# A four-stage sequence kernel: the state kernel built from 16 steps of 32, two tail norms with tokens on partitions, one sum of the spectrum on GpSimd

## The edit

Four things, with new orders of the lists of every engine.

1. The state kernel. A time step is now 32 times q plus r, with q from 0 to 15 and r from 0 to 31 (before: 128 times q plus r, q from 0 to 3). The exponents are 4 GpSimd instructions of 128x512 instead of 16. ScalarE takes two exponentials from each, one for the 32 short steps and one with scale -32 for the 16 long ones. The coefficients are made on GpSimd. Each of the 64 slices loads 128x32 weights and moves 32 columns, and its result takes a 32x32 block of the bank. 16 DMAs then place the blocks of KTM as KTD, from which the bands are cut, and the bands follow their first two stages ahead of the last layer's MLP scaling on VectorE.
2. The norm ahead of the state block: the input product takes the stream itself, the variance is a product with one moving column, and the scale (one number for each token) is applied where the bias is added, with tokens on partitions.
3. The last norm: the centring product gives tokens on partitions, VectorE takes its statistics, and scale and sum with the stream are one instruction. The stream (X3C) is turned earlier, by `last_turn` and `last_copy`.
4. The imaginary sum of the spectrum is done on GpSimd beside the real one on VectorE.

```diff
             def exponents(c):
                 if c == 0:
                     pool.wait_ge(s["la"], 1)
-                tt(E2[:, c * SEQ:(c + 1) * SEQ].rearrange("p (i r) -> p i r", i=4),
-                   LA[:, 4 * c:4 * c + 4].unsqueeze(2).broadcast_to([P, 4, P]),
-                   IOTA.unsqueeze(1).broadcast_to([P, 4, P]), ALU.mult).then_inc(s["e2_arg"], 1)
+                tt(E2[:, c * SEQ:(c + 1) * SEQ].rearrange("p (i r) -> p i r", r=SHORT),
+                   LA[:, 16 * c:16 * c + 16].unsqueeze(2).broadcast_to([P, 16, SHORT]),
+                   IOTA[:, 0:SHORT].unsqueeze(1).broadcast_to([P, 16, SHORT]), ALU.mult).then_inc(s["e2_arg"], 1)
+
+            def coefficients(g):
...
+                tt(CE1[:, :].rearrange("p (i m g d) -> p i m g d", m=4, g=2, d=4)[:, :, :, g],
+                   E1[:, :].rearrange("p (i d m) -> p i m d", m=4, d=4),
+                   CDM[:, g * PAIRS:(g + 1) * PAIRS].unsqueeze(2).unsqueeze(3).broadcast_to([P, PAIRS, 4, 4]),
+                   ALU.mult).then_inc(s["ce1"], 1)
...
             def powers(c):
                 act.wait_ge(s["e2_arg"], c + 1)
                 e = E2[:, c * SEQ:(c + 1) * SEQ]
+                activation(E1[:, 16 * LONG * c:16 * LONG * (c + 1)].rearrange("p (i q) -> p i q", q=LONG),
+                           e.rearrange("p (i r) -> p i r", r=SHORT)[:, :, 0:LONG], ACT.Exp, scale=-float(SHORT)).then_inc(s["e1"], 1)
+                act.wait_ge(s["e1"], c + 1)
                 activation(e, e, ACT.Exp, scale=-1.0).then_inc(s["e2"], 1)
...
             def kernel_slice(i):
                 if i == 0:
-                    pe.wait_ge(s["ce1"], 1)
-                pe.wait_ge(s["e2"], i // 4 + 1)
-                mm(pKERNEL[:, i * 8:i * 8 + 8], tile(E2, i), CE1[:, i * 8:i * 8 + 8]).then_inc(s["k_ps"], 1)
+                    pe.wait_ge(s["ce1"], 2)
+                pe.wait_ge(s["e2"], i // 16 + 1)
+                o = pKERNEL[i % 4 * SHORT:(i % 4 + 1) * SHORT, i // 4 * SHORT:(i // 4 + 1) * SHORT]
+                pair = slice(i * SHORT, (i + 1) * SHORT)
+                mm(o, E2[:, pair], CE1[:, pair]).then_inc(s["k_ps"], 1)
...
+            sp.wait_ge(s["ktm"], 1)
+            for m in range(4):
+                for c in range(4):
+                    sp.dma_start(KTD[m * SHORT:(m + 1) * SHORT, c * P:(c + 1) * P],
+                                 KTM[c * SHORT:(c + 1) * SHORT, m * P:(m + 1) * P]).then_inc(s["ktd"], 16)
...
             def kernel_offset():
-                dve.wait_ge(s["ktm"], 1)
-                tt(KTM[0:1, 0:P], KTM[0:1, 0:P], DP[0:1, :], ALU.add).then_inc(s["kd"], 1)
+                dve.wait_ge(s["ktd"], 16 * 16)
+                o = KTD[0:1, :].rearrange("p (a d g i) -> p d g i a", a=4, d=4, g=2)[:, 0]
+                tt(o, o, DP[0:1, :].rearrange("p (g i a) -> p g i a", g=2, a=4), ALU.add).then_inc(s["kd"], 1)
...
             def tail_variance(k, h):
                 pe.wait_ge(s["t_sq"], norm(k, h))
+                if k == STATES_IN:
+                    for n, j in enumerate(tiles_of(h)):
+                        last = mm(A[h][:, n:n + 1], tile(SQ[k % 2], j), MEAN[:, 0:1])
+                    last.then_inc(s["t_var"], 1)
+                    return
...
             def project_in(h):
-                pe.wait_ge(s["xn3"], h + 1)
+                pe.wait_ge(s["x2"], h + 1)
                 for n, j in enumerate(tiles_of(h)):
-                    last = mm(tile(B[h], n), tile(XN3, j), WINT)
+                    last = mm(tile(B[h], n), tile(X2C, j), WINT)
...
-            def state_normal(h):
-                dve.wait_ge(s["t_rs"], norm(STATES_IN, h))
-                tt(half(XN3, h), half(X2C, h), half(RS[STATES_IN % 2], h), ALU.mult).then_inc(s["xn3"], 1)
-
             def input_bias(h):
                 dve.wait_ge(s["u_ps"], h + 1)
-                tt(tiles(half(U, h)), tiles(left(B[h])), BIN[:, :].unsqueeze(1).broadcast_to([P, TILES // 2, P]),
-                   ALU.add).then_inc(s["u_sum"], 1)
+                dve.wait_ge(s["t_rs"], norm(STATES_IN, h))
+                for n, j in enumerate(tiles_of(h)):
+                    last = stt(out=tile(U, j), in0=tile(B[h], n), scalar=URS[:, j:j + 1], in1=BIN[:, :], op0=ALU.mult, op1=ALU.add)
+                last.then_inc(s["u_sum"], 1)
...
             def spectra(g):
                 dve.wait_ge(s["pr"], g + 1)
-                re, im = blocks(YF[:, 0:SEQ], g), blocks(YF[:, SEQ:2 * SEQ], g)
-                tt(re, re, blocks(PI, g), ALU.subtract)
-                tt(im, im, blocks(PR, g), ALU.add).then_inc(s["spectra"], 1)
+                re = blocks(YF[:, 0:SEQ], g)
+                tt(re, re, blocks(PI, g), ALU.subtract).then_inc(s["spectra"], 1)
...
+            def imaginary(g):
+                pool.wait_ge(s["pr"], g + 1)
+                im = blocks(YF[:, SEQ:2 * SEQ], g)
+                tt(im, im, blocks(PR, g), ALU.add).then_inc(s["imaginary"], 1)
...
             def gated_centre(h):
                 pe.wait_ge(s["gv"], h + 1)
-                mm(left(B[h]), CENT, half(GV, h)).then_inc(s["gc_ps"], 1)
+                for n, j in enumerate(tiles_of(h)):
+                    last = mm(tile(B[h], n), tile(GV, j), CENT)
+                last.then_inc(s["gc_ps"], 1)
...
+            def output_root(h):
+                act.wait_ge(s["g_var"], h + 1)
+                a = slice(2 * h, 2 * h + 2)
+                var = GMV[:, 4 * h:4 * h + 4].rearrange("p (j t) -> p j t", t=2)[:, :, 1]
+                activation(ILV[:, a], var, ACT.Ln, bias=EPSC[:, 0:1]).then_inc(s["g_rs"], 1)
+                act.wait_ge(s["g_rs"], 2 * h + 1)
+                activation(IRS[:, a], ILV[:, a], ACT.Exp, scale=-0.5).then_inc(s["g_rs"], 1)
...
+            def output_stats(h):
+                dve.wait_ge(s["gc_ps"], h + 1)
+                for n, j in enumerate(tiles_of(h)):
+                    last = nc.vector.bn_stats(IST[:, 6 * j:6 * j + 6], tile(B[h], n))
+                part_done(last)
+                for j in tiles_of(h):
+                    last = nc.vector.bn_aggr(GMV[:, 2 * j:2 * j + 2], IST[:, 6 * j:6 * j + 6])
+                last.then_inc(s["g_var"], 1)
+
+            def output_sum(h):
+                dve.wait_ge(s["g_rs"], 2 * h + 2)
+                dve.wait_ge(s["x3_tm"], h + 1)
+                for n, j in enumerate(tiles_of(h)):
+                    last = stt(out=tile(OUT, j), in0=tile(B[h], n), scalar=IRS[:, j:j + 1], in1=tile(X3T, j), op0=ALU.mult, op1=ALU.add)
+                last.then_inc(s["done"], 1)
...
-            residual1(11); kernel_offset(); scaled(10, 0); scaled(10, 1); scaled(10, 2); scaled(10, 3); scaled(11, 0)
-            scaled(11, 1); kernel_bands(0); scaled(11, 2); scaled(11, 3); residual2(10); kernel_bands(1)
-            kernel_bands(2); residual2(11); add_normal(LEFT, 0); add_normal(LEFT, 1); spiking_square(0, 0)
...
+            gains(5); masked(11); merge_first(5); merge_second(5); residual1(10); residual1(11); kernel_offset()
+            kernel_bands(0); kernel_bands(1); scaled(10, 0); scaled(10, 1); scaled(10, 2); scaled(10, 3)
+            scaled(11, 0); scaled(11, 1); scaled(11, 2); scaled(11, 3); kernel_bands(2); residual2(10); residual2(11)
```

More of the change, by code:

```diff
@@ L30 @@
 SECOND_ORDER = (0, 1, 2, 3)
+SHORT = 32
+LONG = SEQ // SHORT
 BETA = 0.9
@@ L209, in build @@
             "sq2 var2 lv2 rs2 h_ps hb hl y_ps resid2 "
-            "la_exp la e1 ce1 ce1_zero e2_arg e2 k_ps ktm kd kv kf_ps kf bout_ps bout_c nmu centb "
+            "la_exp la cdb e1 ce1 ce1_zero e2_arg e2 k_ps ktm ktd kd kv kf_ps kf bout_ps bout_c nmu centb "
             "p_part v_part "
-            "t_sq t_var t_lv t_rs x1 fh_ps f_relu fh fy_ps ym spk cnt_ps x2 xn3 u_ps u_sum bands f_ps pr spectra inv_ps "
-            "second back_even back o_ps x3 mixed xp k2_ps k2_relu k_sq g2_ps g_exp g_ln g_sig v2_ps gv gc_ps xf xf_T done stored").split()
+            "t_sq t_var t_lv t_rs x1 fh_ps f_relu fh fy_ps ym spk cnt_ps x2 u_ps u_sum bands f_ps pr spectra imaginary inv_ps "
+            "second back_even back o_ps x3 mixed xp k2_ps k2_relu k_sq g2_ps g_exp g_ln g_sig v2_ps gv gc_ps x3_T x3_tm g_var g_rs done stored").split()
         s = {name: ctx.enter_context(nc.semaphore(name)) for name in names}
@@ L217, in build @@
         s["attn_in"] = ctx.enter_context(nc.semaphore("attn_in"))
[L221 removed]
+        LEFT, SPIKING, COUNT, STATES_IN, STATES_OUT, SHIFT = range(6)
         def tail_bank(k):
[L224 removed]
+            return C if k in (COUNT, STATES_OUT) else A
         def norm(k, h):
@@ L461, in inverse @@
                 pe.wait_ge(s["spectra"], blk % 2 + 1)
+                pe.wait_ge(s["imaginary"], blk % 2 + 1)
                 o = right(B[blk - 2]) if blk >= 2 else left(A[blk])
@@ L503, in _ @@
[L503 to L522, removed]
@@ L523, in _ @@
-            hidden(5, 3); second(4, 0); second(4, 1); second(4, 2); second(4, 3); second(5, 0); second(5, 1)
[L524 to L527, removed]
@@ L533, in _ @@
[L533 to L537, removed]
@@ L538, in _ @@
```

(100 more changed lines are left out.)

218 lines of the change are left out of this document (107 added, 111 removed).

## The computation

```python
x = x + norm(attn(norm(x)))      # 6 layers: linear attention of 8 heads, then an MLP 128 -> 512 -> 128
x = x + norm(spiking(norm(x)))   # MLP with squared ReLU, 5 spiking steps, mean of the spikes
x = x + norm(state(norm(x)))     # below
x = x + norm(mix(norm(x)))       # token-shifted mix: sigmoid(xr Wr) * (relu(xk Wk)^2 Wv)

def state(x):                    # 64 states for each of 128 channels
    u = (x @ Win.T + bin).T
    A = -exp(-A_log); logdA = A * dt; dB = B * dt
    k = einsum('dn,dnl->dl', C * dB, exp(logdA[:, :, None] * arange(512)))
    y = irfft(rfft(u, 1024) * rfft(k, 1024))[..., :512]
    return (y + u * Dp).T @ Wout.T + bout
```

## Where the time went without the edit

| what | value |
|---|---|
| time, median of 3 runs | 174.82 us (174.78 to 175.17) |
| the profiled execution | 175.2 us, span of its slowest core 173.4 us |
| TensorE matmul busy | 163.1 us, 94% of the span |
| TensorE weight load busy | 134.5 us, 78% |
| ScalarE busy | 116.3 us, 67% |
| VectorE busy | 103.1 us, 59% |
| GpSimd busy | 52.0 us, 30% |
| chain that ended last | PE 83%, DVE 8%, ACT 6%, issue 1% |
| granted TensorE clock | full in every slice |

### One profiled run, no edit

One profiled execution on the slowest core, in us unless ns is written; L12 is line 12 of the kernel. 1 busy time (PEld: TensorE's weight loads), 2 busy tenths in 40 slices (PEclk: granted clock), 3 DMA queues, 4 the chain that ended last, 5 costly groups with the idle time before them and its releaser, 6 DMA issues.

```text
span 173.4 us, 2935 instructions; the slowest of 8 cores (172.1 to 173.4 us)
## 1 busy us (share of the span) xinstructions
PE 163.1 (94%) x945; PEld 134.5 (78%) x947; DVE 103.1 (59%) x328; ACT 116.3 (67%) x321; POOL 52.0 (30%) x98
## 2 busy tenths in 40 slices
PE   7999899999999999999999999999999789888982
PEld 2479687998889888998899889978787578643840
DVE  0749858885558464754468274848768467744232
ACT  2277599847968697858778497679694850128672
POOL 2019894439966960650022102400000000000000
PEclk9999999999999999999999999999999999999999
DMA  4899998000000000000000000000000000000002
GB/s 151 171 307 317 354 361 317 30 2 4 0 0 0 4 2 0 2 4 0 0 0 0 4 0 0 0 4 2 2 0 0 0 4 0 0 0 0 0 4 60
DMA packets 2691, 9.12 MB, mean 53 GB/s; under 512 B 242, under 2 KB 1651, under 8 KB 2548
## 3 DMA queue, kind: packets, MB, share of 16 engines
q1 hardware_dynamic: 2530, 8.67, 15.9%
q10 hardware_dynamic: 146, 0.27, 0.4%
HBM read 8.67 MB, written 0.26 MB: 51 GB/s over the span
## 4 chain that ended last, share of the span: by engine, by line
PE 83%; DVE 8%; ACT 6%; issue 1%; ACTq 0%
PE PS L251 79%; PE PS L255 4%; ACT LV L661 1%; ACT RS L661 1%; ACT SQ L661 1%; ACT E L661 1%; DVE KN L1070 1%; DVE KN L1068 1%; DVE XS L992 1%; DVE QD L1073 0%; DVE VS L1073 0%; DVE E L1120 0%; DVE E L1111 0%; DVE E L1114 0%; ACT QE L661 0%
## 5 line engine op out<-in xcount | busy, mean ns | idle before, releaser
L251 PE MATMUL PS<-SQ,MEAN 128*128 128x256 f32 x76 | 23.7, 398 | 1.8 <-ACT SQ L661 1.6
L251 PE MATMUL PS<-XS,W1F 128*128 128x256 f32 x96 | 24.5, 382 | 0.8 <-DVE XS L992 0.8
L251 PE MATMUL PS<-HL,LAYER 128*128 128x256 f32 x96 | 22.5, 380 | 0.0
L251 PEld LDWEIGHTS PS<-XS,W1F 128*128 128x128 f32 x96 | 17.3, 190 | 4.1 <-issue 1.5
L251 PEld LDWEIGHTS PS<-HL,LAYER 128*128 128x128 f32 x96 | 17.9, 189 | 3.0 <-ACT HL L661 0.3
L661 ACT ACTIVATE LV<-PS,EPSC 128x256 f32<-128x256 f32 x36 | 16.8, 468 | 4.0 <-PE PS L251 3.8
L251 PEld LDWEIGHTS PS<-CE,E 128*128 128x128 f32 x128 | 18.1, 192 | 0.6
L251 PEld LDWEIGHTS PS<-SQ,MEAN 128*128 128x128 f32 x76 | 12.8, 189 | 7.1 <-ACT SQ L661 5.8
L606 POOL TENSOR_SCALAR XA<-XN,LAYER 128x256 f32<-128x256 f32 x12 | 6.7, 556 | 38.9 <-DVE XN L944 38.9
L251 PE MATMUL PS<-CE,E 128*128 128x8 f32 x128 | 16.8, 235 | 0.0
L661 ACT ACTIVATE RS<-LV 128x256 f32<-128x256 f32 x38 | 15.8, 417 | 1.2
(11 more groups left out here) (188 smaller groups left out, 342.6 us busy)
## 6 DMA issues: line engine op xcount, KB each, us to landing
LAYER<-in_layers SPq DMA_DIRECT2D x5, 770.0 KB, 13.6
LATE<-in_tail SPq DMA_DIRECT2D x1, 3137.5 KB, 23.5
LAYER<-in_layers SPq DMA_DIRECT2D x1, 576.0 KB, 7.5
XIN<-in_x SPq DMA_DIRECT2D x2, 128.0 KB, 3.6
CONST<-in_early ACTq DMA_DIRECT2D x1, 256.0 KB, 3.5
out<-QE SPq DMA_DIRECT2D x2, 128.0 KB, 1.9
LAYER<-in_layers SPq DMA_DIRECT2D x1, 194.0 KB, 3.8
STATE<-in_ssm SPq DMA_DIRECT2D x1, 128.0 KB
```

Source lines behind the costliest of these rows:

```text
L251: return nc.tensor.matmul(o, l, r, start=start, stop=stop, skip_group_check=True)
```

## Expected

It took TensorE to bound the six layers and short steps over all engines the tail: 174.8 - 7 (slices) - 1.3 (state input norm) - 0.4 (imaginary sums) - 2.1 (end) + 0.5 (DMAs, bands) = 164.5 us, range 161 to 169.

## On the chip

Slower: a run takes 6.7% more time than it did.

The changed kernel takes 186.5 and 186.9 us, against a median of 174.99 us before: the ratio is 1.067, with a 95% interval of 1.0639 to 1.0702. It is slower by some 11.7 us. Since some executions have half of the chip at a lower granted clock whatever the kernel, and the first four experiments had it throughout, with the kernel before as well (180.43 us), only executions and cores without it are compared, and those four experiments go by the median span of the cores with the full clock, which is 172.7 us over 26 cores for the kernel before.

The account below looks back on a forecast made before the run.

Parts of the forecast that it names:

- the DMAs and the bands ahead of the last scaling: Ahead of the last layer's MLP scaling: the 16 DMAs and the bands may hold VectorE for some 0.5 us.
- this way to a slower kernel: Slices as dear as before, DMAs late, VectorE waiting 4 us ahead of the last MLP, TensorE's clock lost: 177 us.
- the slower side: Whole kernel: the chance given to a time slower than before by over 0.3%, 0.04.
- TensorE bounds the six layers: Six layers: TensorE busy all 10.00 us between 70 and 80 us, ScalarE 7.02, VectorE 6.20; the chain almost all PE.
- the largest term, 7 us: Six layers: 10 us come off TensorE, 3 go to waits in the chain of norm, queries, softmax, merge; 7 are left.
- The size of the slices: State kernel's 64 slices on TensorE: 0.06 us a record, about 7.7 us instead of 18, 10 us off TensorE.
- The tail: Behind the layers, short steps over all engines: 1.3 us less at the state input norm, 0.4 imaginary sums, 2.1 the end.
- The norm by token ahead of the state block: Tail, state input norm: no full-size multiply, Ln and Exp on two columns with the product beside them, 1.3 us less.
- the last norm by token: End of the tail: loses square, variance product, one addition and the turn; 4.7 us become about 2.6, 2.1 less.
- The imaginary sums: Tail: the 0.43 us sum leaves VectorE twice, GpSimd takes longer for one; 0.4 us less.

Follow-up runs that it names:

- the first four experiments: Changed kernel with four straight DMAs, 173.7 us; with the wait moved, 175.75; kernel before with narrow weight loads, 173.3; with the tail's three changes alone, 169.6.

## Afterwards

### Why the prediction was wrong

I predicted 164.5 us (161 to 169) and a kernel that is faster; it takes 186.7 us (the middle of 186.5 and 186.9) and is slower by 6.7%.

The main cause of the outcome is one wait, which the change puts on the path. SyncE issues the 16 DMAs that place the state kernel one after the other, 10.96 us for all, and VectorE's list has the work on their result ahead of the last layer's MLP scaling. VectorE stood for 8.9 us, TensorE emptied, and its granted clock fell from the full 2.4 to 1.2 GHz, so that the MLP behind the wait took 1.8 us more from its first scaling on (7.68 against 5.88 us). With 4 DMAs of the same bytes in the place of 16, which leaves out the placing of the blocks, the cores took 173.7 us against 183.0, with the clock full and this MLP at 5.90 us; with the 16 DMAs kept and only the VectorE work on them moved behind the first norm of the tail, 175.75 us. The Trainium skill, "DMA: Bandwidth & Descriptors", section "Issuing engines are not separate DMA queues", says that the sequencer's time to initiate a DMA is usually small relative to the DMA itself. It was not small here: about 0.6 us an issue beside 1.8 us to landing, and 16 of them in a row make six times the landing.

I had given "the DMAs and the bands ahead of the last scaling" 0.5 us; the last layer's MLP took 10.9 us more. This term was mis-sized by a factor of some twenty. Its second half was about right: with the four DMAs, and the bands in the same place, the MLP took 0.8 us more than before. The issues of the 16 DMAs are the other 10.1. The row that shows it was in the trace of the kernel before, in SyncE's own timeline, which the prediction did not use: five loads of weights issued in 3.93 us. Sixteen at that pace are 12.6 us, an estimate from this row, and in the kernel before the copy they follow ended at 114.7 us and the scaling behind them began at 117.57, so there was room for 2.9. SyncE's row, and then the copy and the scaling:

```profile
3.57 3.93 SPq L240 DMA_DIRECT2D LAYER<-in_layers  x5
7.54 0.74 SPq L241 DMA_DIRECT2D LATE<-in_tail  x1
...
113.67 1.07 ACT L664 ACTIVATE KTM<-PS 128x256 f32<-128x256 f32 x2
...
117.57 0.42 DVE L999 TENSOR_TENSOR QD<-PS,RS 128x256 f32<-128x256 f32 x1 [2.12 <-ACT RS L661]
```

I had named this way to a slower kernel: narrow slices that cost as much as the wide ones, late DMAs, a wait of 4 us and a lost clock, 177 us in all. The slices became cheap, so one of its conditions did not come; the wait was more than twice as long, and the time was 10 us beyond it. I gave the slower side 0.04.

The second step that failed is "TensorE bounds the six layers", read from a busy time of 10.00 us in 10 and from a chain that was almost all TensorE. From it came the largest term, 7 us. The size of the slices, the products that make the state kernel, was right or better: their 128 records went from 16.8 to 5.4 us of busy time, 11.4 less, where I had taken 10 off. It reached the end nowhere. Layers 3 to 5 took 56.52 us before and 56.45 after. And when only the slices' weight loads in the kernel before were narrowed, with all its lists kept, the span went from 172.7 to 173.3 us, and layers 2 to 5 took 75.5 us against 75.0. The slices had been placed in TensorE's waits, and a filled wait looks like a bound: in layers 3 to 5 the chain that ended last was TensorE's alone before, and with the narrow loads TensorE was 66% of it and the layers took no less time. What is left as the bound is, by that chain, the round from norm to queries, softmax, merge, MLP and back over four engines, TensorE's other products among them; no run takes that round apart. The Trainium skill, "Perfetto Trace Analysis", section "Identifying the Most-Contended Engine", calls the matmul busy share a bad measure of how close TensorE is to its limit, because matmuls are pipelined, and advises, beside the arithmetic done, the busy share of weight loads. That the matmul share misleads agrees with this trace. The share of weight loads did not help either: they were busy for 9.50 us in 10, fell to 8.08 with the narrow loads, and the time did not move.

The new lists of the layers cost 3.6 us, which I had not counted: 2.7 us in the second layer, where VectorE waits for GpSimd's 4.84 us of coefficients and the centring behind them, and 0.9 in the first on the slowest core, where two VectorE instructions of the decay took 1.31 and 0.65 us ahead of a residual sum. Moving the first off the path gave 1.2 us, moving the second 0.5 more; why the second layer still took 1.4 us more than before stays open. With both moved and four straight DMAs the kernel, which still leaves out the placing of the blocks, took 174.57 us against 175.12 before; its cores have a median span of 172.0 us. The kernel before with the changes of the tail alone has 169.6, so the new state kernel and its lists cost 2.4 us even then.

The tail came out nearly as forecast: 3.2 us less against 3.8. Alone in the kernel before, its three changes brought the span from 172.7 to 169.6 us. The norm by token ahead of the state block gave 1.3 us between the last sum of the stream and the first band (4.31 to 2.97), as said, and the last norm by token 2.1 us (7.69 to 5.58), as said. The imaginary sums gave nothing, not 0.4: GpSimd needs 0.96 us for what VectorE did in 0.42, so the inverse transform waits for it. From VectorE's first product with the spectrum to the first sum behind the inverse it was 4.30 us before and is 4.61; to the second pair of sums it was 6.41 and is 6.40. Another 0.3 us went between the first band and the first product with the spectrum (3.63 to 3.95), where I had nothing.

### What to carry to other kernels

Before a chain of small DMAs is put on a path, price its issues from the issuing queue's own timeline (here 0.6 to 0.8 us each, and the same 0.6 for 32 rows as for 128) and ask which in-order list stands behind them; put the consumer where it is not yet needed, or make one DMA of many. An engine that is busy all the time with filling work is not thereby the bound: ask whether the stretch gets shorter when the filler goes, best by making the filler cheap and leaving all else. Here the cheaper filler gave nothing. Where cores of one execution differ, compare them: the time is that of the slowest, and what it has that the others lack is the place to look.

### What the runs showed of the hardware

A DMA from SBUF to SBUF cost SyncE's queue 0.60 us of issue for 128 rows of 512 bytes (four in 2.41 us) and about as much for 32 rows (most took 0.59 us, and 16 took 10.96). In the changed kernel TensorE stood idle from about 123 to 131 us; its granted clock averaged 0.61 from 125 to 130 us, 0.50 (1.2 GHz) from 130 to 135, and 0.87 from 135 to 140, and in the run with four DMAs it stayed at 1.00 through that stretch.

A fp32 product with 128x32 loaded weights and 32 moving columns is very cheap when many stand in a row: 12 records (six products) spanned 0.32 us, where 128 records with 128 loaded columns and 8 moving ones took 16.8 us of busy time. With 32 loaded and 8 moving columns, scattered among other products, the 128 records still took 10.1 us.

The VectorE product of the coefficients took 0.22 us over 128 partitions before; it began 0.05 us ahead of the GpSimd instruction beside it. In the changed kernel its two halves of 64 partitions took 1.31 and 0.65 us on the slowest core, while GpSimd instructions of 1.26 and 0.69 us ran; each ended within 0.1 us of GpSimd's. The other cores are the comparison, for they reach this place at different times. The profiles of four kernels have these two halves ahead of the residual sum: the changed kernel, the one with four DMAs, the one with the wait moved, and the one with the tail's weights moved, with eight cores each. On 20 of these 32 cores one of the halves began while GpSimd's 1.26 us instruction on `LAYER` and `WSUM` ran: it took 1.21 to 1.31 us and ended within 0.1 us of the end of that instruction. On the other 12 both halves began ahead of it and took 0.22 to 0.36 us each, also where it started before they ended. By these times VectorE's instruction was held until GpSimd's was done when it began second. With the decay behind the residual sum the halves took 0.51 and 1.01 us on all eight cores and stood ahead of the first scaling: on one of them it began 2.5 us after the residual sum, against 1.9 on a core where neither half was held and the decay stood ahead of the sum. No run changes the GpSimd instruction alone.
